# Two of the shared expert's eight jobs placed inside the last cross attention, in a decoder layer on one core

**Profile.** One profiled execution on the slowest core, in us unless ns is written; L12 is line 12 of the kernel. 1 busy time (PEld: TensorE's weight loads), 2 busy tenths in 40 slices (PEclk: granted clock), 3 DMA queues, 4 the chain that ended last, 5 costly groups with the idle time before them and its releaser, 6 DMA issues.

```text
span 780.7 us, 19944 instructions
## 1 busy us (share of the span) xinstructions
PE 682.9 (87%) x8038; PEld 460.4 (59%) x8038; DVE 484.6 (62%) x1262; ACT 430.3 (55%) x887; POOL 231.2 (30%) x223
## 2 busy tenths in 40 slices
PE   0398799999998999999897799897999999999971
PEld 0255566656566666666555554684666666667860
DVE  6565787785778877775765468654434333333787
ACT  2596759759587795956434447523444443443332
POOL 4403141303113040101007720042444444441671
PEclk9999899999999999999999879889999999999985
DMA  6799500000000000000002993010111111110334
GB/s 209 226 359 349 183 3 2 2 3 2 3 2 3 2 2 3 2 4 1 3 2 75 334 381 126 1 55 14 62 61 57 55 62 61 55 51 26 95 97 139
DMA packets 48709, 61.91 MB, mean 79 GB/s; under 512 B 5937, under 2 KB 39567, under 8 KB 48620
## 3 DMA queue, kind: packets, MB, share of 16 engines
q1 hardware_dynamic: 41756, 45.00, 17.2%
q0 software_dynamic: 4944, 13.51, 5.5%
q10 hardware_dynamic: 1920, 2.13, 0.8%
HBM read 31.53 MB, written 29.10 MB: 78 GB/s over the span
## 4 chain that ended last, share of the span: by engine, by line
PE 64%; DVE 15%; ACT 15%; issue 3%; DMA 2%; ACTq 0%; SPq 0%; DVEq 0%
PE psum L1173 13%; PE psum L1195 7%; PE psum L1117 5%; PE psum L1030 4%; PE psum L932 3%; PE psum L1009 3%; PE psum L803 3%; PE psum L1183 2%; ACT late L1418 2%; PE psum L996 2%; ACT early L1358 2%; PE psum L1133 2%; ACT early L1280 2%; PE psum L1005 2%; PE psum L1033 1%
## 5 line engine op out<-in xcount | busy, mean ns | idle before, releaser
L1173 PE MATMUL psum<-early,late 128*128 x468 | 107.4, 379 | 0.8 <-issue 0.8
L719 POOL TENSOR_TENSOR early<-x,early 128x512 f32<-128x512 f32 x40 | 52.1, 1325 | 84.7 <-PE psum L856 81.0
L774 POOL TENSOR_TENSOR late<-late 128x512 bf16<-128x512 f32 x39 | 42.5, 1091 | 111.7 <-ACT late L1502 111.7
L803 PE MATMUL psum<-late,ident_bf 125*128 125x512 bf16 x260 | 71.9, 400 | 2.6 <-DVE x L1764 2.6
L1173 PEld LDWEIGHTS psum<-early,late 128*128 128x128 bf16 x468 | 45.8, 98 | 47.5 <-issue 1.2
L2000 DVE TENSOR_TENSOR late<-late,psum 128x512 f32<-128x512 f32 x39 | 26.9, 689 | 63.7 <-PE psum L1173 60.9
L728 POOL TENSOR_TENSOR early<-early 128x512 f32<-128x512 f32 x16 | 17.5, 1092 | 159.8 <-DVE early L1739 159.7
L754 POOL DMA_INDIRECT x_slots<-x,slot x32 | 34.4, 1075 | 91.6 <-DVE slot L1884 83.2
L1702 DVE TENSOR_TENSOR early<-early 128x512 f32<-128x512 f32 x56 | 45.2, 807 | 22.1 <-PE psum L932 15.8
L1195 PE MATMUL psum<-early,late 128*128 x468 | 57.5, 273 | 0.0
L1502 ACT ACTIVATE late<-late 128x512 bf16<-128x512 f32 x39 | 24.6, 630 | 56.1 <-DVE late L2000 56.1
(11 more groups left out here) (288 smaller groups left out, 1536.8 us busy)
## 6 DMA issues: line engine op xcount, KB each, us to landing
x_slots<-zeros SPq DMA_DIRECT2D x1, 17280.0 KB, 53.5
y_slots<-late SPq DMA_DIRECT2D x39, 128.0 KB, 1.7
early<-in_w1T SPq DMA_DIRECT2D x8, 512.0 KB, 11.0
early<-in_w3T SPq DMA_DIRECT2D x8, 512.0 KB, 11.1
early<-in_w2T SPq DMA_DIRECT2D x8, 512.0 KB, 11.2
x<-in_x SPq DMA_DIRECT2D x8, 256.0 KB, 6.8
out<-x SPq DMA_DIRECT2D x16, 128.0 KB, 1.9
early<-in_norm_w SPq DMA_DIRECT2D x1, 640.0 KB, 6.0
```

The costliest lines, as they stand in the source:

```text
L719: e.tensor_tensor(xn[:, j].rearrange("p (i d) -> p i d", i=NT), x[:, b * NT:(b + 1) * NT, :], bcast(norm_w[:, j], NT), ALU.mult).then_inc( ...
L774: e.tensor_tensor(tl_r[k % 2], h_r[k % 2], th_r[k % 2], ALU.subtract).then_inc(*th_g.of(k, "lo"))
L803: e.matmul(banks[2], ident_bf[0:KH, :], pick[0:KH].rearrange("p n k -> p (n k)")[:, 0:512], start=True, stop=True)
L1173: mm = e.matmul(bank[:], xx[:, d, :], w_part(expert + 1, half, part, d * F, F), start=pi == 0 and d == 0, stop=pi == 2 and d == DC - 1)
```

**Starting point.**

| what | value |
|---|---|
| time, median of 3 runs | 780.8 us |
| the profiled execution's own time | 782.5 us |
| its span in the profile | 780.7 us |
| mean granted TensorE clock | 0.952 |
| busy: PE, PEld, DVE, ACT, POOL | 682.9, 460.4, 484.6, 430.3, 231.2 us |
| last sequence's cross attention begins on PE | 432.6 us |
| its router begins on PE | 491.4 us |
| tiles | about 533 to 720 us |
| gathers of the tiles' results issued on POOL | 723.9 to 765.4 us |

**Reference program.**

```python
def gla_scan(q, k, v, gk):                       # per head, over L = 256 positions
    def step(S, inp):
        qt, kt, vt, gt = inp
        S = jnp.exp(gt)[..., None] * S + kt[..., None] * vt[..., None, :]
        return (S, jnp.einsum('bhk,bhkv->bhv', qt, S))
...
def _L0_xattn_ref(query, key, value, mask, ...):  # 16 heads of 16
    scores = jnp.einsum('bhqd,bhkd->bhqk', Q, K) / np.sqrt(D_K)
    scores = jnp.where(mask == 0, jnp.float32(-1000000000.0), scores)
    attn = jax.nn.softmax(scores, axis=-1)
...
def _L0_ffn_ref(x, gate_w, gate_bias, w1, w2, w3, sw1, sw2, sw3):
    def _mlp(x, w1, w2, w3):
        h = jax.nn.silu(x @ w1.T) * (x @ w3.T)
        return h @ w2.T
    scores = jax.nn.softmax(xt @ gate_w.T, axis=-1)
    _, indices = jax.lax.top_k(scores + gate_bias, 2)
...
    for e in range(E):                            # E = 8 experts, 2 chosen for each token
        y = y + _mlp(xt, w1[e], w2[e], w3[e]) * combine[:, e:e + 1]
    z = _mlp(xt, sw1, sw2, sw3)                   # the shared expert, every token
    return (y + z).reshape(shape)
x = _layernorm(x + _L0_attn_ref(x, ...))          # gated linear attention, ternary weights
x = _layernorm(x + _L0_xattn_ref(x, ctx, ctx, mask, ...))
x = _layernorm(x + _L0_ffn_ref(x, ...))
```

**Change tried.** Two of the eight shared jobs now run inside the last sequence's cross attention (E0 = 2), in front of its exponentials; three run between the last router and the tiles as before, and three beside the gathers and end sums in place of five. The early jobs use their own ring of buffers, laid over key and value areas of the cross attention that the earlier sequences have finished with; `sil_s` holds both the activated product and what `h_r` held. Jobs ahead of the tiles put both halves of their result into bank 4 and add it to `x` with one VectorE instruction. ScalarE loads its silu table and goes back to the exponential table once more. The plan of all engines for all eight sequences is a new one, and with it the order of all their instructions; `STEP_W`, the planned distance of the weights' splits, is 1.35 in place of 1.6. Of the plan the diff below shows only a few rows (of TensorE the first turn, the first and last cross, the last router; of ScalarE the last cross); calls that only pass the new arguments are cut.

```diff
--- before.py
+++ after.py
@@ -76,230 +76,227 @@
 PLAN = {
     "tensor": {
...
-        "turn": [[28.33, 29.31, 32.86, 33.78, 34.72],
...
-        "cross": [[95.14, 96.46, 99.39, 101.1, 103.08, 105.18, 108.28, 110.44, 112.77, 118.24, 127.4, 130.55, 141.43],
...
-                  [435.15, 436.47, 439.4, 441.11, 443.09, 445.06, 448.29, 449.05, 451.38, 454.27, 457.02, 460.4, 466.13]],
...
-                   [478.28, 480.01]],
...
+        "turn": [[20.37, 21.36, 24.9, 25.82, 28.34],
...
+        "cross": [[87.71, 89.21, 92.14, 94.15, 96.01, 98.13, 101.12, 102.11, 104.44, 107.82, 112.47, 115.62, 122.39],
...
+                  [401.49, 402.8, 405.73, 407.45, 409.43, 411.58, 421.98, 422.87, 425.19, 428.09, 431.79, 434.88, 440.61]],
...
+                   [451.85, 453.58]],
...
     "scalar": {
...
-                  [435.81, 448.62, 450.74, 451.23, 453.64, 454.12, 456.38, 456.87, 459.28, 459.76, 464.1, 470.48, 477.14]],
...
+                  [402.15, 422.43, 424.55, 425.04, 427.45, 428.9, 431.15, 431.64, 433.76, 434.24, 438.58, 444.74, 450.71]],
...
@@ -480,7 +477,8 @@
         tile_row = carve("route", [P, NTT])
         old_keys = xkz.rearrange("p c b u k -> p (c b u k)")
         cm = old_keys[:, 0:6 * NT * E * E].rearrange("p (i a b) -> p i a b", i=6 * NT, a=E)
-        place["experts"] = [late, DC * B * 2 * S2]
+
+        place["experts"] = [late, 12192]
         nb8 = carve("experts", [P, E, E])
         n8, start8, ends8, dn8, off8 = (carve("experts", [P, E]) for _ in range(5))
         tile_cmp = carve("experts", [P, NTT, E])
@@ -495,23 +493,37 @@
 
         CH = 256
         JOBS = TILES * P // CH
-        S = 3
+        S = 5
+        E0 = 2
         FP = FC // 2
         assert NTT % 2 == 1
-        xch_r = ring("experts", 2, [P, DC, CH], BF16)
-        xcl_r = ring("experts", 2, [P, DC, CH], BF16)
-        sil_r = ring("experts", 2, [P, F])
-        h_r = ring("experts", 2, [P, F])
-        hh_r = ring("experts", 2, [P, FC, CH], BF16)
-        hl_r = ring("experts", 2, [P, FC, CH], BF16)
+
+        place["shared"] = [late, DC * B * 2 * S2 // 2]
+        sil_s = ring("shared", 2, [P, F])
+        assert place["shared"][1] <= DC * B * 2 * S2 - 2 * S2
+        place["shared"] = [late, DC * B * 2 * S2]
+        xch_r = ring("shared", 2, [P, DC, CH], BF16)
+        xcl_r = ring("shared", 2, [P, DC, CH], BF16)
+        hh_r = ring("shared", 2, [P, FC, CH], BF16)
+        hl_r = ring("shared", 1, [P, FC, CH], BF16)
+        assert place["shared"][1] <= DC * B * 2 * S2 + (B - 1) * GX * DC * 48
+        place["queries"] = [late, DC * B * 2 * S2 + B * GX * DC * 48 + DC * GX * 2 * L]
+        hl_r += ring("queries", 1, [P, FC, CH], BF16)
+
+        place["tiles"] = [late, DC * B * 2 * S2 + B * GX * DC * 48]
         XTN = 4
-        xt_r = ring("experts", XTN, [P, D])
-        xth_r = ring("experts", 2, [P, DC, P], BF16)
-        xtl_r = ring("experts", 2, [P, DC, P], BF16)
-        th_r = ring("experts", 2, [P, F], BF16)
-        tl_r = ring("experts", 2, [P, F], BF16)
-        hT_r = ring("experts", 2, [P, 2, FC, P], BF16)
-        yt_r = ring("experts", 2, [P, D])
+        xt_r = ring("tiles", XTN, [P, D])
+        sil_r = ring("tiles", 2, [P, F])
+        h_r = ring("tiles", 2, [P, F])
+        xth_r = ring("tiles", 2, [P, DC, P], BF16)
+        xtl_r = ring("tiles", 2, [P, DC, P], BF16)
+        yt_r = ring("tiles", 2, [P, D])
+        assert place["tiles"][1] <= DC * B * 2 * S2 + B * GX * DC * 48 + DC * GX * 2 * L
+        place["tiles"] = place["queries"]
+        th_r = ring("tiles", 2, [P, F], BF16)
+        tl_r = ring("tiles", 2, [P, F], BF16)
+        hT_r = ring("tiles", 2, [P, 2, FC, P], BF16)
+        assert place["tiles"][1] <= 12192
         YAN = TILES
         place["final"] = [early, 3 * CW]
         ya_r = ring("final", YAN, [P, 2, D])
@@ -618,15 +630,19 @@
             return w_bf[:, q * 2 * CW + part:q * 2 * CW + part + CW]
 
         JOB = 9.0
-        T_W = 437.64 + 1.0
-        STEP_W = 1.6
+        T_W = 403.97 + 1.0
+        STEP_W = 1.35
+
+        T_E = T_W + 4
+        JOB_E = 6.0
+        T_SILU_E = PLAN["scalar"]["router"][B - 2][1] + 0.1
         ROUTER = PLAN["vector"]["router"]
         T_ROUTE = [ROUTER[GB[0]][0] + 4.0, ROUTER[GB[1]][0] + 3.0, ROUTER[GB[2]][0] + 1.2]
         STEP = (1.2, 0.6, 0.3)
         T_SH = PLAN["tensor"]["router"][B - 1][0] + 0.5
         T_SILU = PLAN["scalar"]["router"][B - 1][1] + 0.3
         TILE = 6.0
-        T_TILES = T_SH + S * JOB + 5.0
+        T_TILES = T_SH + (S - E0) * JOB + 5.0
 
         def tile_at(k):
             return T_TILES + min(k, NTT) * TILE + max(k - NTT, 0) * 4.5
@@ -795,8 +811,10 @@
 
             def warm():
 
-                for _ in plan["warm"]:
-                    yield
+                for at in plan["warm"]:
+                    yield
+                    if at > T_E:
+                        w.wait_ge(*shh_a.at(E0 * FP - 1, "sil"))
                     w.wait_ge(*con_a.at(0, "pick"))
                     if out_av:
                         w.wait_ge(*out_v.at(out_av[-1], "r1"))
@@ -1086,12 +1104,13 @@
                     e.matmul(banks[5][:, (j + 1) * E:(z + more) * E], ones[:], bcast(sel[:, j, :], z + more - 1 - j), start=False, stop=False)
                 e.matmul(at, before, sel[:, a:z, :].rearrange("p i n -> p (i n)"), start=False, stop=True).then_inc(*rg_p.of(g, "pos"))
 
-            def shared_x(job):
+            def shared_x(job, first):
                 if job == 0:
                     w.wait_ge(*proj_a.at(B - 1, "zT"))
                 elif job == S:
                     w.wait_ge(*tx_v.at(NTT - 1, "lo"))
                 w.wait_ge(*shx_v.at(job - 1, "lo"))
+                w.wait_ge(*shy_v.at(max(first - 1, job - 3), "y1"))
                 for c in range(DC):
                     for i in range(CH // P):
                         mm = e.transpose(banks[4][:, c * CH + i * P:c * CH + (i + 1) * P], x[:, job * (CH // P) + i, c * P:(c + 1) * P], ident[:])
@@ -1117,43 +1136,43 @@
                                 mm = e.matmul(bank[:, q * CH:(q + 1) * CH], w_part(0, k, part, d * F + f * P, P), xx[:, d, :], start=pi == 0 and d == 0, stop=pi == 2 and d == DC - 1)
                     mm.then_inc(*shh_p.of(fj, "gu"[k]))
 
-            def shared_y(job):
+            def shared_y(job, last):
+
                 hh, hl = hh_r[job % 2], hl_r[job % 2]
                 for i in range(CH // P):
-                    bank = banks[6 + i]
+                    at = banks[4][:, i * D:(i + 1) * D] if job < S else banks[6 + i][:, 0:D]
                     w.wait_ge(*shh_v.at(job * FP + FP - 1, "lo"))
-                    if job == 0:
-                        w.wait_ge(*(rout_a.at(B - 1, "x2T") if i == 0 else rout_v.at(B - 1, "sub")))
+                    if job < S:
+                        w.wait_ge(*shx_v.at(min(job + 2, last - 1), "lo"))
                     elif job == S:
                         w.wait_ge(*ty_a.at(NTT - 1 - i, "y"))
-                    else:
-                        w.wait_ge(*shy_v.at(job - 1, f"y{i}"))
+                    w.wait_ge(*shy_v.at(job - 1, f"y{i}"))
                     for pi, (hx, part) in enumerate([(hh, HI), (hh, LO), (hl, HI)]):
                         for f in range(FC):
-                            mm = e.matmul(bank[:, 0:D], hx[:, f, i * P:(i + 1) * P], w_part(0, 2, part, f * D, D), start=pi == 0 and f == 0, stop=pi == 2 and f == FC - 1)
+                            mm = e.matmul(at, hx[:, f, i * P:(i + 1) * P], w_part(0, 2, part, f * D, D), start=pi == 0 and f == 0, stop=pi == 2 and f == FC - 1)
                     mm.then_inc(*shy_p.of(job, f"y{i}"))
 
-            def shared(first, last, T):
+            def shared(first, last, T, step):
                 yield T
-                w.wait_ge(*x_a.at(B - 1, "x1"))
-                shared_x(first)
+                w.wait_ge(*x_a.at(last - 1, "x1"))
+                shared_x(first, first)
                 for job in range(first, last):
                     if job + 1 < last:
                         yield T + 1.0
-                        shared_x(job + 1)
+                        shared_x(job + 1, first)
                     for fp in range(FP):
                         yield T + 2.0 + 3.0 * fp
                         shared_h(job, fp)
                         if fp == 0 and job > first:
                             yield T + 4.0
-                            shared_y(job - 1)
-                    T += JOB
+                            shared_y(job - 1, last)
+                    T += step
                 yield T + 3.0
-                shared_y(last - 1)
+                shared_y(last - 1, last)
 
             def tile_x(k):
                 w.wait_ge(xt_sem[k % XTN], 16 * (k // XTN + 1))
-                w.wait_ge(*(tx_v.at(k - 1, "lo") if k else shx_v.at(S - 1, "lo")))
+                w.wait_ge(*(tx_v.at(k - 1, "lo") if k else shy_v.at(S - 1, "y1")))
                 for c in range(DC):
```

(180 more changed lines are left out.)

92 lines of the change are left out of this document (14 added, 78 removed), and 181 rows, old and new, of the table PLAN.

**After the run.** New time over old: 1.0149, so slower.

The changed kernel takes 794.91 us (median of 4 runs, 787.41 to 799.45) against 780.75 us; the ratio is 1.0149, 95% interval 1.0114 to 1.0184, which puts it at about 792 us. Its span is 797.7 us and its mean granted clock 0.930.

The account below looks back on a forecast made before the run. The attention stage was taken as bound by in-order queues waiting for each other, the end by back-to-back gathers and VectorE's backlog. 780.8 - 14 + 5 - 5.5 = 766.3, forecast 766 us, between 750 and 781 with 8 in 10.

Parts of the forecast that it names:

- 14 (attention): Attention stage up to the last cross attention's start: the new plan's order was taken to save 14 us.
- 5 (last cross attention): Last cross attention up to its router: two early jobs mostly fill TensorE's gaps, so they add only 5 us.
- 5.5 (end): Gathers and end sums: two jobs fewer remove VectorE's backlog behind the last gather, saving about 5.5 us.
- The matmul time: Last cross attention on TensorE: each early job's matmuls take 8.2 us, 16.4 us for the two.
- The other side: Attention gains nothing, the jobs delay the exponentials by their full 16.4 us: 792 us; any slower result had chance 0.13.

**Why the prediction was wrong.**

The forecast was 766 us, from 780.8 - 14 (attention) + 5 (last cross attention) - 5.5 (end). Measured was 1.49% more than before, about 792 us, outside its range of 750 to 781 and on the other side. Two terms failed: the 14 us gained in the attention stage were nothing, and the 5 us paid in the last cross attention were 12.7.

**The main cause of the loss is that the two early jobs stand on the path of the last cross attention.** With the jobs moved and the old order kept the kernel took 795.06 us, a ratio to the kernel before of 1.0172 (1.0103 to 1.0241), no different from the changed one's 1.0149; with the new order and the jobs left where they were it took 781.47 us against 780.55 (ratio 0.9982 to 1.0049). From the last cross attention's start to its router the kernel before needs 58.8 us, the changed one 71.6, and the five other kernels with early jobs 68.5 to 76.6; the kernel with the new order and no early jobs needs 62.7, with 20 us at a granted clock of 0.59 in it. The end gives back only 5.8 us.

- **The failed step on the price of the early jobs** was "PE mostly runs warming matmuls or waits there, so most of it fills gaps", priced at 5 us. The matmul time was right (17.4 us measured, 16.4 forecast), but it did not fall into gaps. In TensorE's fixed order, matmuls of the jobs stand before the transposes that the exponentials depend on, and these came 38.5 us behind the start in place of 27.3; in the kernel with the jobs and the old order, 43.2. VectorE had their input ready at 28.9 us, and for the other 9.6 us they stood behind the jobs' matmuls (1.3 us before). The kernel before has 25.3 us of warming matmuls in this stretch, but only 8.2 us of them, and 3.8 us of waits, ahead of these transposes; the longest row, 10.3 us, lies behind the exponentials, ahead of the router. The Trainium skill says, in "PSUM — Partial Sum Buffer", section "Engine vs sequencer instructions", that matmuls start and complete in program order; the trace agrees, with the router's transposes starting right behind the last warming matmul although their input had been ready for 4.4 us.
- **The price is not matmul time alone.** With two thirds of the early jobs' matmuls left out, the transposes came 6.3 us sooner (34.6 us behind the start against 40.9 in a kernel that has them all and the same order there), and TensorE's wait for VectorE's last subtraction of a job grew from 2.07 to 6.41 us. With one early job in place of two they still came at 37.3 us, with 4.69 us of such a wait (the whole stretch took 73.2 us; 4.5 us of what it took behind the transposes are extra, at a lower granted clock than in the changed kernel). A job put there brings its whole chain (matmul, silu, product, copy, subtraction, matmul), whose VectorE steps stand in one queue with the splits of the expert weights, 1.22 us each; the transposes' own input, from the same queue, was ready 2.9 us later than before.
- **The warming matmuls became a wait, which the prediction didn't count.** In the changed kernel 44 of them, 9.66 us, are planned between the output projection and the router. In the kernel before, the 47 that stood there ended 1.01 us before the router could start. In the changed kernel x was ready at 508.50 us and the router began at 512.89: 4.4 us lost (2.4 to 4.4 us in the other kernels with early jobs and the full row). So of the 12.7 us, 8.4 is x being ready later and 4.3 is this wait. Without the last 20 of them the ratio to the kernel before was 1.0083 in place of 1.0149; the intervals (1.0048 to 1.0117, and 1.0114 to 1.0184) just meet.
- **The failed step on the attention** was "the old plan forecasts the stage well", from which 14 us of the new plan's shorter times were taken as gain. The old plan's 280.9 us for six sequences and the measured 279.0 agreed, but the plan's times only set an order, and that match said nothing about the new plan. The same six sequences under the new order took 278.1 us (431.5 - 153.4, the kernel with the new order alone), not 266.5. The start of the stage ran the same way: the turns began 8 us earlier (21.5 against 29.1 us), and then TensorE stood still 10.68 us for the context's inputs, whose transfers were issued at 33.5 us in place of 24.7, since the new order quantises the weights later and these transfers wait for it. The first cross attention started at 107.4 us there and at 101.1 to 104.2 in the others with this order, against 103.2 before.
- **The end was right**, with its mechanism: the gathers take 39.9 to 41.5 us from first to last in all eight kernels, and two jobs fewer behind them were worth 5.8 us (5.5 forecast). One job fewer there already gives all of it: with four late jobs the end took 51.1 us, with three 51.0.
- Not forecast, and small: tiles to first gather is 0.6 to 1.6 us longer in all kernels with early jobs. The cause stays open.

- **The other side had been named**: no gain in the attention and the jobs' 16.4 us paid in full, 792 us. The first half is what the runs show. That the total agrees to 1 us is partly luck: the stretch grew by 12.7 us, through a queue and a row of warming matmuls, not by the jobs' own time, and the total moves with the clock (787.4 us at a mean granted clock of 0.944, 796.7 us at 0.934).

By stretches, for a kernel with the changed order from the last sequence on and no slump at 400 us: -1.7 (attention) + 15.1 (last cross attention) - 0.8 + 1.3 (router to gathers) - 6.0 (end) = 7.9 us, from two single executions; the ratio of that kernel, 1.0143, makes it 11 us. The changed kernel's runs spread over 12 us (787.4 to 799.5 us, mean granted clock 0.944 to 0.930). The longest of them has the slump, 20 us at a granted clock of 0.56, and reached the last cross attention some 10 us late. How much of the 1.49%, 12 us, is such slumps, and what brings them on, stays open.

**What to carry to other kernels.**

Work moved into a stretch with a low share of useful time can be free only if it stands behind, in each engine's fixed order, what the critical chain needs next; look at the instruction that follows the insertion on every engine it touches, and price the job's whole chain, not its busy time on one engine. Fillers such as the warming matmuls stand in that order too: when the plan around them shifts, they can end up in front of something that is ready. A planner's own times are weak evidence for a gain, even when its old total matched the chip: here the total agreed within 2 us, and the 14 us that the new one promised were not there. Before moving work out of a tail, find what else paces it; here one job was enough to reach the gathers' own pace.

**What the runs showed of the hardware.**

- TensorE ran at the lower of its two clocks (1.2 GHz) while its matmul row was full. In the kernel before the granted clock was 0.50 from 445 to 455 us with PE busy 10 of 10 us, in and around 24 float32 matmuls of 16 columns. It was 1.00 up to 442 us; before it fell TensorE had waited 3.55 us for VectorE, and it was back at 1.00 from 460 us, behind 8 warming matmuls. With the new order and no early jobs it fell during a wait of 2.90 us and stayed at 0.50 from 440 to 476 us, with PE busy all the time from 460 us on; in the changed kernel's profile it was 0.56 from 400 to 420 us with PE busy 20.00 of 20 us, 7.1 us of it on 32 float32 matmuls of 32 by 77; before it fell TensorE had waited 0.88 and 1.10 us. The Trainium skill ("TensorE: Matmul & The Clock Gate", Part 1, "What's actually happening") says that the throttled state is the default and that activity releases it; here 16 us of a full row, as the profile counts it, did not.
- With the new order and no early jobs the mean granted clock was 0.931 to 0.943, where the kernel before had 0.944 to 0.956 in the same session, at nearly equal times. The new plan has 214 warming matmuls, the old one 260; no run shows whether that is the reason.
- The 32 gathers kept a mean pace of 1.26 to 1.31 us each in every kernel (0.95 us and mostly 0.30 of issue), and in the changed kernel the chain that ended last ran through them: 786.70 to 790.27 us was the last gather and its landing.
